# A prologue over 49 tiles with three x buffers, standardising on ScalarE, and edge work in pieces behind each tile

## Chip, cores and metric

One NeuronCore of a Trainium2 chip runs the whole kernel. The metric is the device time of one execution in microseconds. Before the change it is 2818.79 us, the median of three executions (2816.93 to 2820.13).

## What is computed

The input is x (6250 nodes of 256 values) with 200000 edges sorted by destination. The first block normalises each row, multiplies it by W and averages over incoming edges; the second is a graph attention that picks two of four experts for each node, which are two-layer networks.

```python
def _layernorm(x, axis=-1, eps=1e-05):
    m = jnp.mean(x, axis=axis, keepdims=True)
    v = jnp.var(x, axis=axis, keepdims=True)
    return (x - m) / jnp.sqrt(v + eps)
...
        xt = jnp.einsum('ni,oi->no', x, W) + b
        out = jax.ops.segment_sum(xt[src], tgt, num_segments=num_nodes)
        deg = jax.ops.segment_sum(jnp.ones_like(tgt, dtype=x.dtype), tgt, num_segments=num_nodes)
        out = out / (deg + 1.0)[:, None]
...
    edge_index = jnp.stack([src, dst])
    x = x + _L0_gnn_ref(_layernorm(x, axis=-1), L0_gnn_W, L0_gnn_b, edge_index)
    x = x + _L0_ffn_ref(_layernorm(x, axis=-1)[None], ...)[0]
```

## The kernel before

The kernel has four phases. The **prologue** (to about 200 us) turns x into X16, the rows of the first normalised product in a high and a low fp16 half. The main loop (to about 1.1 ms) sums them over the edges by one-hot matmuls, node tile by node tile. The attention loop follows, and then the experts.

In the prologue x is 49 tiles of 128 rows (NT), in seven batches of seven (BT). SyncE loads a batch into one of two buffers of `xb` (line 512), once DVE has released the buffer by `xb_free`. It also loads the edges, stores the packed edge rows ahead of batch 2 (line 507), and copies x to `x_pad` in DRAM behind the last batch (522). Each engine runs an order written out by hand, and semaphores join them:

- DVE, for each batch: `row_stats` of the next batch (bn_stats and bn_aggr, lines 1184 and 1187), reciprocal of the deviation (1269), and then for each tile the standardisation to `xs` (1274) and, three tiles back, `low` (1192), the low half of the product. Behind the seven tiles come one of four steps in counting edge rows (`running_sums`, `row_counts`, `most_passes`, `step_table`) and one part of `compact`. That packs the second edge list (`pack_edges`), merges ten slices into a tail of 256 keys (`push_back`), sorts the tail in 36 stages (`order_back`), counts and unpacks it (`count_back`, `unpack_edges`).
- ACT: `deviations`, a square root for a batch (702); for each tile `keep_turned`, which copies the turned tile out of PSUM (708), and `high`, which writes the high half (714).
- TensorE: `turn_row`, two transposes (892), and `through_W`, the product with W in fp32 (900), one tile behind. A product waits for the `low` four tiles back, which frees its PSUM bank.

After the last tile DVE clears C (1291), casts and hands over the sorted rows; SyncE stores them, GpSimd gathers the first edge rows, and the main loop begins with the matmuls of line 937.

Of the kernel before, what the change touches and what calls it, by code (L numbers as in the profile page):

```python
# [16 lines left out]
P = 128  # L17
# [78 lines left out]
def gnn_moe(nc, x, src, dst, W, b, W_gat, att_src, att_dst, b_gat, ln_g, ln_b, W1, b1, W2, b2, edges, out):  # L96
# [33 lines left out]
    with ExitStack() as ctx:  # L130
# [49 lines left out]
        rstd = sb("rstd", [P, 2, BT], F32)  # L180
        scratch = nc.sbuf_base
# [43 lines left out]
        xb = sb("xb", [P, 2, BT, D], F32, g1)  # L225
# [143 lines left out]
        xb_in = [sem(f"xb_in{h}") for h in range(2)]  # L369
# [51 lines left out]
        xb_free = sem("xb_free")  # L421
# [70 lines left out]
        def _(sp):  # L492
# [9 lines left out]
            for b_ in range(NT // BT):  # L502
                if b_ == 2:
                    sp.wait_ge(rows_packed, 1)
                    shifts = etab.rearrange("(p b c) e -> c p b e", b=EPR // P, c=P // GRAIN)
                    for c in range(P // GRAIN):
                        sp.dma_start(shifts[c], srcn[0:EROWS, c * GRAIN:c * GRAIN + EPR].rearrange("p (b e) -> p b e", e=P)).then_inc(etab_stored, 16)
                if b_ >= 2:
                    sp.wait_ge(xb_free, b_ - 1)
                last_b = b_ == NT // BT - 1  # L510
                full = BT - 1 if last_b else BT
                sp.dma_start(xb[:, b_ % 2, 0:full, :], x_t[:, b_ * BT:b_ * BT + full, :]).then_inc(xb_in[b_ % 2], 16)
                if last_b:
                    sp.dma_start(xb[0:LAST, b_ % 2, BT - 1, :], x[(NT - 1) * P:N, :]).then_inc(xb_in[b_ % 2], 16)
# [180 lines left out]
        def _(act):  # L695
# [19 lines left out]

            deviations(0)
            for t in range(NT):
                if t % BT == 0 and t + BT < NT:
                    deviations(t // BT + 1)
                keep_turned(t)  # L720
                if t >= 1:
                    high(t - 1)
            high(NT - 1)
# [363 lines left out]
        def _(v):  # L1087
# [91 lines left out]
            def row_stats(b_):  # L1179
                if b_ == NT // BT - 1:  # L1180
                    v.wait_ge(xb_in[b_ % 2], 16 * (b_ // 2 + 1) + 16)
                else:
                    v.wait_ge(xb_in[b_ % 2], 16 * (b_ // 2 + 1))
                link(*[vec.bn_stats(stats[:, k, :], xb[:, b_ % 2, k, :]) for k in range(BT)])
# [3 lines left out]
                v.sem_inc(stats_ready, 1)  # L1188

# [22 lines left out]
            def order_back(k):  # L1212

                assert len(SLICES) % 2 == 0
                for j in range(k - 1, -1, -1):
                    n = k * (k - 1) // 2 + k - 1 - j
                    here, there = tails[n % 2], tails[1 - n % 2]
                    if k == 8:
                        cut = lambda t: t.rearrange("p (s a n) -> p s a n", a=2, n=1 << j)
                        link(vec.tensor_tensor(cut(there)[:, :, 0, :], cut(here)[:, :, 0, :], cut(here)[:, :, 1, :], ALU.min),  # L1220
                             vec.tensor_tensor(cut(there)[:, :, 1, :], cut(here)[:, :, 0, :], cut(here)[:, :, 1, :], ALU.max))
                        continue
                    cut = lambda t, d: t.rearrange("p (b d m) -> p d b m", d=2, m=1 << k)[:, d, :, :].rearrange("p b (s a n) -> p b s a n", a=2, n=1 << j)
                    ops_ = []
                    for d in range(2):
                        low_, high_ = cut(here, d)[:, :, :, 0, :], cut(here, d)[:, :, :, 1, :]
                        ops_.append(vec.tensor_tensor(cut(there, d)[:, :, :, d, :], low_, high_, ALU.min))
                        ops_.append(vec.tensor_tensor(cut(there, d)[:, :, :, 1 - d, :], low_, high_, ALU.max))
                    link(*ops_)
# [477 lines left out]
```

## Time and profile before

| | us |
|---|---|
| Median of three executions | 2818.79 |
| Profiled execution, time | 2817.6 |
| Profiled execution, span | 2815.6 |
| TensorE busy | 2444.0 |
| DVE busy | 2186.7 |
| ACT busy | 1638.6 |
| GpSimd busy | 1061.1 |

Busy times are sums over the span of the profiled execution. The engines work side by side, so they don't add up to the span. A wait in the profile is the idle time of an engine in front of an instruction, and behind the arrow stands what ended it.

### The profile page before, as it was taken

To read this page: it belongs to the slowest core of one execution; us is meant where nothing else is said; L and a number is where in the kernel's file an instruction comes from. 1 tells how busy PE (TensorE), PEld (TensorE's weight loads), DVE (VectorE), ACT (ScalarE), POOL (GpSimd) and SP (SyncE) were. 2 spreads that over 40 slices of the span, in tenths; PEclk is the share of its full clock that TensorE was granted. 3 is DMA by queue.
4 is the path that set the end of the run, shared out by engine and by line. 5 is a ranking of instruction groups with operands and counts; after the bars stand their busy time and mean duration, and the time that the engine had idled before them with its cause. 6 is when DMAs were issued, how large, how long until landed. Compare 5 with 4: busy or idle time off the path is not lost. (4 is left out here: it accounts for less than half of the span.)

```text
span 2815.6 us, 77445 instructions
## 1 busy us (share of the span) xinstructions
PE 2444.0 (87%) x26176; PEld 2079.2 (74%) x26176; DVE 2186.7 (78%) x6983; ACT 1638.6 (58%) x2261; POOL 1061.1 (38%) x1388
## 2 busy tenths in 40 slices
PE   3449999999999994788888888888888849999999
PEld 2339999999999994677777777777777726666666
DVE  6768888888888884888888888888888775555556
ACT  2224444444444443777777777777777745455555
POOL 0002222222222221777777777777777500000000
PEclk9769999999999997899999999999999979999999
DMA  4210000000000004121122121112111110000000
GB/s 132 102 49 19 23 24 25 24 23 23 23 23 23 23 23 130 32 36 32 35 35 35 32 36 35 33 35 36 31 36 35 22 68 15 7 15 15 7 15 17
DMA packets 112471, 97.62 MB, mean 35 GB/s; under 512 B 41851, under 2 KB 96027, under 8 KB 112315
## 3 DMA queue, kind: packets, MB, share of 16 engines
q1 hardware_dynamic: 83675, 85.14, 10.2%
q0 software_dynamic: 28768, 12.15, 4.7%
q8 instruction: 13, 0.21, 0.0%
q14 instruction: 15, 0.12, 0.0%
HBM read 79.84 MB, written 23.76 MB: 37 GB/s over the span
## 5 line engine op out<-in xcount | busy, mean ns | idle before, releaser
L684 POOL DMA_INDIRECT rows<-att_table,istage x848 | 845.5, 997 | 282.5 <-issue 282.2
L1013 PE MATMUL PS<-M,S 128*128 128x260 f16 x6784 | 791.6, 277 | 164.7 <-DVE M L1543 164.6
L1013 PEld LDWEIGHTS PS<-M,S 128*128 128x128 f16 x6784 | 657.9, 98 | 279.3 <-issue 172.7
L732 ACT CAST C<-PS 128x392 f16<-128x392 f32 x800 | 402.1, 503 | 471.6 <-PE PS L937 471.6
L945 PE MATMUL PS<-XR,C 128*128 128x257 f16 x2499 | 603.5, 278 | 0.0
L946 PE MATMUL PS<-XR,C 128*128 128x256 f16 x2499 | 590.0, 272 | 0.0
L784 ACT ACTIVATE ST<-lob,minus_node 128x1024 f16<-128x1024 f16 x432 | 460.0, 1135 | 4.2 <-DMA lob<-lo_rows 4.2
L937 PE MATMUL PS<-OHC,Sl 128*128 128x98 f16 x3200 | 420.7, 266 | 2.2 <-DVE OHC L1325 2.2
L789 ACT ACTIVATE ST<-ST 128x4096 f16<-128x4096 f16 x108 | 390.7, 3617 | 0.1
L1323 DVE TENSOR_TENSOR Sl<-iota_four,low 128x512 f16<-128x512 f16 x800 | 336.6, 421 | 36.7 <-DVE mv L1357 16.2
L937 PEld LDWEIGHTS PS<-OHC,Sl 128*128 128x128 f16 x3200 | 312.1, 115 | 13.4 <-issue 2.5
L1497 DVE TENSOR_SCALAR S<-iota_lo,estage 128x512 f16<-128x512 f16 x848 | 294.6, 358 | 0.0
L1325 DVE TENSOR_TENSOR OHC<-iota_key,key 128x392 f16<-128x392 f16 x800 | 284.1, 355 | 0.0
L1058 PE MATMUL PS<-AG,W1h 128*128 (+1 forms) x1248 | 265.9, 369 | 16.8 <-DVEq L1642 14.7
L945 PEld LDWEIGHTS PS<-XR,C 128*128 128x128 f16 x2499 | 259.4, 104 | 23.8
L946 PEld LDWEIGHTS PS<-XR,C 128*128 128x128 f16 x2499 | 254.5, 102 | 21.9
L844 ACT ACTIVATE hh<-PS,b1T,esc 128x512 f32<-128x512 f32 (+1 forms) x208 | 155.3, 752 | 191.4 <-PE PS L1058 182.5
L1070 PE MATMUL PS<-W2h,hh 128*128 128x256 f16 x2352 | 263.2, 273 | 1.5 <-DVE hh L1654 1.5
L1654 DVE SCALAR_TENSOR_TENSOR hh<-hh,esc 128x512 f16<-128x512 f32 (+1 forms) x208 | 145.3, 719 | 152.2 <-ACT hh L848 151.9
L1070 PEld LDWEIGHTS PS<-W2h,hh 128*128 128x128 f16 x2352 | 229.5, 98 | 36.7 <-issue 1.9
L1543 DVE TENSOR_TENSOR M<-vh,Hm 128x2080 f16<-128x2080 f16 x212 | 253.8, 1239 | 3.6
L1058 PEld LDWEIGHTS PS<-AG,W1h 128*128 128x128 f16 x1248 | 116.3, 96 | 152.4 <-issue 17.6
(309 smaller groups left out, 2398.9 us busy)
## 6 DMA issues: line engine op xcount, KB each, us to landing
lob<-lo_rows SPq DMA_DIRECT2D x108, 256.0 KB, 3.3
rows<-att_table,istage POOLq DMA_INDIRECT x848
xin<-x_pad SPq DMA_DIRECT2D x50, 128.0 KB, 2.1
x_next<-xnew SPq DMA_DIRECT2D x50, 128.0 KB, 1.8
XR<-x_next SPq DMA_DIRECT2D x7, 896.0 KB, 11.2
x_pad<-in_x_dram SPq DMA_DIRECT2D x1, 6250.0 KB
out_dram<-XR SPq DMA_DIRECT2D x12, 512.0 KB
W_see<-in_L_ffn_W_dram SPq DMA_DIRECT2D x100, 56.0 KB, 1.9
```

The source lines that it names most:

```text
L684: pool.indirect_dma_start(rows[:, h, k, :], None, atable, bass.IndirectOffsetOnAxis(ap=istage[:, h * BC + k:h * BC + k + 1], axis=0)).then ...
L732: nc.scalar.copy(C[:, h, :, k * CPS * WN:(k + 1) * CPS * WN].rearrange("p a (w r) -> p w a r", r=WN), PS[:, k % 2, 0:CPS * KW].rearrange(" ...
L784: last = nc.scalar.activation(ST[:, h, j, :], lob[:, h, :], ACT.Abs, bias=minus_node[:, j:j + 1])
L789: nc.scalar.activation(flat_st, flat_st, ACT.Relu, bias=1.0, scale=-1.0).then_inc(turned_kept, 1)
L937: last = nc.tensor.matmul(PS[:, k % 2, w * KW:(w + 1) * KW], Sl[:, k % RING, :, w], OHC[:, k % RING, :, w], start=True, stop=True)
L945: nc.tensor.matmul(PS[:, PSY + h, 0:AGW], C[:, h, a, :], X16[:, a, D:2 * D + 1], start=(a == 0), stop=False, skip_group_check=True)
L946: last = nc.tensor.matmul(PS[:, PSY + h, 0:D], C[:, h, a, :], X16[:, a, 0:D], start=False, stop=(a == NHB - 1), skip_group_check=True)
L1013: last = nc.tensor.matmul(PS[:, j, 0:HIV], S[:, h, r, j * P:(j + 1) * P], M[:, h, r, part * HIV:(part + 1) * HIV], start=False, stop=False ...
L1058: last = nc.tensor.matmul(PS[:, c, 0:nt * P], W1h[:, wpart, a, e, c * P:(c + 1) * P], rhs, start=(a == 0 and wpart + xpart == 0), stop=(a ...
L1070: last = nc.tensor.matmul(o, hh[:, e % 2, hpart, c, t * P:(t + 1) * P], W2h[:, wpart, e, c, :], start=(c == 0 and hpart + wpart == 0), sto ...
L1323: vec.tensor_tensor(Sl[:, k % RING, :, :], iota_four[:, :, :], low16[:, k * CPS:(k + 1) * CPS].unsqueeze(1).to_broadcast([P, P, CPS]), ALU ...
L1497: return vec.tensor_scalar(S[:, h, r, :], iota_lo[:, :], estage[:, h, r:r + 1], None, ALU.is_equal)
```

## The change

`xb` gets a third buffer, and SyncE takes batch 3's load, not batch 2's, behind the stores of the edge rows; a buffer is free when its seven tiles are standardised (`xs_ready`), and `xb_free` goes. DVE no longer standardises: `coefficients` computes the reciprocal and minus mean times reciprocal for seven rows, and ACT applies them as scale and bias of an Identity activation (`standard`), two tiles ahead of `keep_turned`. `row_stats` of the next batch moves behind a batch's second `low`, the square root into ACT's fourth tile, and `coefficients` behind the fifth `low`. Every tile of DVE begins with its own `low`, and counting and compaction are cut into pieces, one behind each tile (`pieces_of`). The clear of the last tile's unused rows in xb is dropped. The diff's core:

```diff
+        shift = sb("shift", [P, 2, BT], F32)
...
-        xb = sb("xb", [P, 2, BT, D], F32, g1)
+        xb = sb("xb", [P, 3, BT, D], F32, g1)
...
-                if b_ == 2:
+                if b_ == 3:
                     sp.wait_ge(rows_packed, 1)
                     shifts = etab.rearrange("(p b c) e -> c p b e", b=EPR // P, c=P // GRAIN)
                     for c in range(P // GRAIN):
                         sp.dma_start(shifts[c], srcn[0:EROWS, c * GRAIN:c * GRAIN + EPR].rearrange("p (b e) -> p b e", e=P)).then_inc(etab_stored, 16)
-                if b_ >= 2:
-                    sp.wait_ge(xb_free, b_ - 1)
+                if b_ >= 3:
+                    sp.wait_ge(xs_ready, BT * (b_ - 2))
                 last_b = b_ == NT // BT - 1
                 full = BT - 1 if last_b else BT
-                sp.dma_start(xb[:, b_ % 2, 0:full, :], x_t[:, b_ * BT:b_ * BT + full, :]).then_inc(xb_in[b_ % 2], 16)
+                sp.dma_start(xb[:, b_ % 3, 0:full, :], x_t[:, b_ * BT:b_ * BT + full, :]).then_inc(xb_in[b_ % 3], 16)
...
+            def standard(t):
+                b_, k = t // BT, t % BT
+                if k == 0:
+                    act.wait_ge(coef_ready, b_ + 1)
+                if t >= BT:
+                    act.wait_ge(xs_turned, t - BT + 1)
+                nc.scalar.activation(xs[:, k, :], xb[:, b_ % 3, k, :], ACT.Identity, scale=rstd[:, b_ % 2, k:k + 1],
+                                     bias=shift[:, b_ % 2, k:k + 1]).then_inc(xs_ready, 1)
+
             deviations(0)
+            standard(0)
+            standard(1)
             for t in range(NT):
-                if t % BT == 0 and t + BT < NT:
-                    deviations(t // BT + 1)
                 keep_turned(t)
                 if t >= 1:
                     high(t - 1)
+                if t % BT == 3 and t // BT + 1 < NT // BT:
+                    deviations(t // BT + 1)
+                if t + 2 < NT:
+                    standard(t + 2)
             high(NT - 1)
...
+            def coefficients(b_):
+                v.wait_ge(std_ready, b_ + 1)
+                link(vec.reciprocal(rstd[:, b_ % 2, :], std[:, b_ % 2, :]))
+                link(vec.scalar_tensor_tensor(shift[:, b_ % 2, :], mv[:, b_ % 2, :, 0], -1.0, rstd[:, b_ % 2, :], ALU.mult, ALU.mult))
+                v.sem_inc(coef_ready, 1)
...
-            def pack_edges():
-
-                v.wait_ge(edges2_loaded, 32)
-                link(vec.tensor_scalar(en[:, E1:2 * E1], en[:, E1:2 * E1], (1 << 13) - 1, None, ALU.min),
-                     vec.tensor_scalar(en[:, 0:E1], en[:, 0:E1], N - 1, None, ALU.min))
-                link(vec.tensor_scalar(en[:, E1:2 * E1], en[:, E1:2 * E1], 13, None, ALU.logical_shift_left))
-                link(vec.tensor_tensor(keys_i, keys_i, en[:, E1:2 * E1], ALU.bitwise_or))
-                link(vec.tensor_scalar(keys_i, keys_i, TAGGED, None, ALU.bitwise_or))
+            def pack_edges(part):
+
+                if part == 0:
+                    v.wait_ge(edges2_loaded, 32)
+                    link(vec.tensor_scalar(en[:, E1:2 * E1], en[:, E1:2 * E1], (1 << 13) - 1, None, ALU.min),
+                         vec.tensor_scalar(en[:, 0:E1], en[:, 0:E1], N - 1, None, ALU.min))
+                if part == 1:
+                    link(vec.tensor_scalar(en[:, E1:2 * E1], en[:, E1:2 * E1], 13, None, ALU.logical_shift_left))
+                if part == 2:
+                    link(vec.tensor_tensor(keys_i, keys_i, en[:, E1:2 * E1], ALU.bitwise_or))
+                    link(vec.tensor_scalar(keys_i, keys_i, TAGGED, None, ALU.bitwise_or))
...
-            def order_back(k):
+            def order_back(k, j):
...
-            def compact(b_):
-
-                if b_ == 1:
-                    pack_edges()
-                if 2 <= b_ <= 3:
-                    for n in range(5 * (b_ - 2), 5 * (b_ - 2) + 5):
-                        push_back(n)
-                for k in ((), (), (), (1, 2, 3), (4, 5), (6, 7), (8,))[b_]:
-                    order_back(k)
-                if b_ == NT // BT - 1:
+            def pieces_of(t):
+
+                hops = {1: running_sums, 9: row_counts, 16: most_passes, 23: step_table}
+                if t in hops:
+                    hops[t]()
+                    return
+                if 2 <= t <= 4:
+                    pack_edges(t - 2)
+                if 5 <= t <= 15 and t != 9:
+                    push_back(t - 5 - (t > 9))
+                stages = [(k, j) for k in range(1, 9) for j in range(k - 1, -1, -1)]
+                if 17 <= t <= 35 and t != 23:
+                    first = 2 * (t - 17 - (t > 23))
+                    for k, j in stages[first:first + 2]:
+                        order_back(k, j)
+                if t == 36:
                     count_back()
+                if t == 38:
                     unpack_edges()
 
+            assert NT > 38
             row_stats(0)
-            for b_ in range(NT // BT):
-                if b_ + 1 < NT // BT:
-                    row_stats(b_ + 1)
-                v.wait_ge(std_ready, b_ + 1)
-                link(vec.reciprocal(rstd[:, b_ % 2, :], std[:, b_ % 2, :]))
-                for k in range(BT):
-                    t = b_ * BT + k
-                    if t >= BT:
-                        v.wait_ge(xs_turned, t - BT + 1)
-                    last = vec.tensor_scalar(xs[:, k, :], xb[:, b_ % 2, k, :], mv[:, b_ % 2, k, 0:1], rstd[:, b_ % 2, k:k + 1], ALU.subtract, ALU.mult)
-                    last.then_inc(xs_ready, 1)
-                    if t >= 3:
-                        low(t - 3)
-                v.wait_ge(xs_ready, (b_ + 1) * BT)
-                if b_ == NT // BT - 3:
-                    link(vec.memset(xb[LAST // 32 * 32:P, b_ % 2, BT - 1, :], 0.0))
-                v.sem_inc(xb_free, 1)
-                for at, do in enumerate((running_sums, row_counts, most_passes, step_table)):
-                    if b_ == at:
-                        do()
-                compact(b_)
-            for t in range(NT - 3, NT):
+            coefficients(0)
+            for t in range(NT):
                 low(t)
+                if t % BT == 1 and t // BT + 1 < NT // BT:
+                    row_stats(t // BT + 1)
+                if t % BT == 4 and t // BT + 1 < NT // BT:
+                    coefficients(t // BT + 1)
+                pieces_of(t)
 
```

## Rows read from the trace of the kernel before

**Rows 1.** the page's forty slices of the span, granted TensorE clock

```profile
PEclk9769999999999997899999999999999979999999
```

**Rows 2.** waits, 38 to 180 us: engine, waiting line <- releaser: total, times, longest

```profile
PE PS L892 <- DVE xs L1274: 58.4, 7, 11.8
...
DVE XR L1192 <- ACT XR L714: 30.7, 34, 2.9
```

**Rows 3.** busy time by window: length, engines, clock, DMA share, GB/s

```profile
40.00:178.00 138.00, 75.74 (x315) 59.33 (x315) 98.36 (x371) 39.27 (x104) 1.33 (x1) 0.74 0.27 89
```

**Rows 4.** groups of DVE instructions, 40 to 178 us: busy, mean ns, idle before

```profile
L1274 DVE TENSOR_SCALAR xs<-xb,mv,rstd 128x256 f32<-128x256 f32 x49 | 19.6, 406 | 0.3
...
L1184 DVE BATCH_NORM_STATS2 stats<-xb 128x6 f32<-128x256 f32 x35 | 11.9, 412 | 4.3 <-DMA xb<-in_x_dram 4.2
L1209 DVE TENSOR_TENSOR AG<-AG 128x256 f32<-128x256 f32 x10 | 4.3, 425 | 0.6 <-DVE pcol L1160 0.2 <-DVE info L1170 0.2
```

**Rows 5.** timeline around a batch's end: start, length (us), engine, line, operation

```profile
74.63 2.39 DVE L1184 BATCH_NORM_STATS2 stats<-xb 128x6 f32<-128x256 f32 x7
...
77.79 0.20 DVE L1269 RECIPROCAL rstd<-std 128x7 f32<-128x7 f32 x1 [0.16 <-DVE mv L1187]
...
78.50 0.69 PE L892 MATMUL PS<-identf,xs 128*128 128x128 f32 x2 [8.38 <-DVE xs L1274]
```

**Rows 6.** timeline, the last two tiles of batch 0

```profile
47.88 0.47 ACT L714 ACTIVATE XR<-PS,wsc 128x256 f16<-128x256 f32 x1 [0.35 <-PE PS L900]
47.90 1.03 PE L900 MATMUL PS<-WT,Sl 128*128 128x256 f32 x4
48.26 0.36 ACT L708 COPY Sl<-PS 128x256 f32<-128x256 f32 x1
...
48.99 1.03 PE L900 MATMUL PS<-WT,Sl 128*128 128x256 f32 x4
```

**Rows 7.** windows as in rows 3, the clock changing its level

```profile
52.00:52.50 0.50, 0.00 (x0) 0.00 (x0) 0.00 (x0) 0.00 (x0) 0.00 (x0) 0.67 1.10 387
...
65.50:66.00 0.50, 0.50 (x4) 0.50 (x3) 0.00 (x0) 0.34 (x1) 0.00 (x0) 0.68 0.00 0
```

**Rows 8.** timeline of TensorE at the lower clock

```profile
61.58 1.91 PE L900 MATMUL PS<-WT,Sl 128*128 128x256 f32 x4
...
63.72 1.91 PE L900 MATMUL PS<-WT,Sl 128*128 128x256 f32 x4
```

**Rows 9.** timeline of DVE from batch 5's end to the last low

```profile
148.15 0.22 DVE L1227 TENSOR_TENSOR AG<-AG 128x64 f32<-128x64 f32 x1
...
156.81 0.20 DVE L1269 RECIPROCAL rstd<-std 128x7 f32<-128x7 f32 x1
...
170.21 0.29 DVE L1234 TENSOR_SCALAR AG<-AG 128x256 f32<-128x256 f32 x1
...
176.48 1.26 DVE L1192 SCALAR_TENSOR_TENSOR XR<-PS,wsc,XR 128x256 f16<-128x256 f32 x3
```

**Rows 10.** timeline of the first tiles

```profile
36.62 0.30 ACT L702 ACTIVATE std<-mv,consts 128x7 f32<-128x7 f32 x1 [26.37 <-DVEq L1188]
...
40.53 1.11 PE L892 MATMUL PS<-identf,xs 128*128 128x128 f32 x4 [4.63 <-DVE xs L1274]
...
44.30 0.48 DVE L1192 SCALAR_TENSOR_TENSOR XR<-PS,wsc,XR 128x256 f16<-128x256 f32 x1 [2.86 <-ACT XR L714]
...
46.23 0.48 DVE L1192 SCALAR_TENSOR_TENSOR XR<-PS,wsc,XR 128x256 f16<-128x256 f32 x1 [1.12 <-ACT XR L714]
```

**Rows 11.** timeline, first building matmul of the main loop

```profile
201.82 0.53 PE L937 MATMUL PS<-OHC,Sl 128*128 128x98 f16 x4 [2.21 <-DVE OHC L1325]
```

**Rows 12.** groups of ACT instructions by shape, whole span

```profile
L848 ACT ACTIVATE hh<-hh,esc 128x512 f16<-128x512 f32 x192 | 131.7, 710 | 0.0
...
L702 ACT ACT_TABLE_LOAD x1 | 1.3, 1283 | 0.0
```

**Rows 13.** the page's part 5, a dense matmul of the main loop

```profile
L945 PE MATMUL PS<-XR,C 128*128 128x257 f16 x2499 | 603.5, 278 | 0.0
```

More of the change, by code:

```diff
@@ L367, in gnn_moe @@
         arows_in = [sem(f"arows_in{h}") for h in range(2)]
-        xb_in = [sem(f"xb_in{h}") for h in range(2)]
+        xb_in = [sem(f"xb_in{h}") for h in range(3)]
         see_in = sem("see_in")
@@ L420, in gnn_moe @@
         idx_ready = sem("idx_ready")
-        xb_free = sem("xb_free")
+        coef_ready = sem("coef_ready")
         erows_in = sem("erows_in")
@@ L1180, in row_stats @@
                 if b_ == NT // BT - 1:
-                    v.wait_ge(xb_in[b_ % 2], 16 * (b_ // 2 + 1) + 16)
+                    v.wait_ge(xb_in[b_ % 3], 16 * (b_ // 3 + 1) + 16)
                 else:
-                    v.wait_ge(xb_in[b_ % 2], 16 * (b_ // 2 + 1))
-                link(*[vec.bn_stats(stats[:, k, :], xb[:, b_ % 2, k, :]) for k in range(BT)])
+                    v.wait_ge(xb_in[b_ % 3], 16 * (b_ // 3 + 1))
+                link(*[vec.bn_stats(stats[:, k, :], xb[:, b_ % 3, k, :]) for k in range(BT)])
                 if b_ >= 2:
@@ L1210, in push_back @@
                 link(vec.tensor_tensor(at, at, here, ALU.min))
-            def order_back(k):
+            def order_back(k, j):
                 assert len(SLICES) % 2 == 0
[L1215 to L1229, printed above, removed]
@@ new lines, in order_back @@
+                n = k * (k - 1) // 2 + k - 1 - j
+                here, there = tails[n % 2], tails[1 - n % 2]
+                if k == 8:
+                    cut = lambda t: t.rearrange("p (s a n) -> p s a n", a=2, n=1 << j)
+                    link(vec.tensor_tensor(cut(there)[:, :, 0, :], cut(here)[:, :, 0, :], cut(here)[:, :, 1, :], ALU.min),
+                         vec.tensor_tensor(cut(there)[:, :, 1, :], cut(here)[:, :, 0, :], cut(here)[:, :, 1, :], ALU.max))
+                    return
@@ new lines, in order_back @@
+                cut = lambda t, d: t.rearrange("p (b d m) -> p d b m", d=2, m=1 << k)[:, d, :, :].rearrange("p b (s a n) -> p b s a n", a=2, n=1 << j)
+                parts = []
+                for d in range(2):
+                    low_, high_ = cut(here, d)[:, :, :, 0, :], cut(here, d)[:, :, :, 1, :]
+                    parts.append(vec.tensor_tensor(cut(there, d)[:, :, :, d, :], low_, high_, ALU.min))
+                    parts.append(vec.tensor_tensor(cut(there, d)[:, :, :, 1 - d, :], low_, high_, ALU.max))
@@ L1231, in count_back @@
+                link(*parts)
             def count_back():
@@ L1249, in unpack_edges @@
                 vec.tensor_copy(lohi[:, 0:NB, 0, :], lo_f.rearrange("p (q r) -> p q r", r=BC))
-            def compact(b_):
-                if b_ == 1:
-                    pack_edges()
-                if 2 <= b_ <= 3:
-                    for n in range(5 * (b_ - 2), 5 * (b_ - 2) + 5):
-                        push_back(n)
-                for k in ((), (), (), (1, 2, 3), (4, 5), (6, 7), (8,))[b_]:
-                    order_back(k)
-                if b_ == NT // BT - 1:
+            def pieces_of(t):
+                hops = {1: running_sums, 9: row_counts, 16: most_passes, 23: step_table}
+                if t in hops:
+                    hops[t]()
+                    return
+                if 2 <= t <= 4:
[8 more added lines that the diff above has]
+                if t == 36:
```

2 lines of the change are left out of this document (1 added, 1 removed).

## The prediction

> **What bounds the kernel now.** I read the page's forty slices first. The granted clock is low longest in slices two and three, 70 to 211 us [rows 1]; the dips further on lie at changes of phase that the diff does not touch. The levels are 2.4 and 1.2 GHz. This stretch is the end of the prologue, which runs to about 200 us: 49 tiles of x are standardised, turned, multiplied by W and split into high and low halves, while VectorE (DVE) also prepares the edge lists. The other 2600 us are loops that the diff does not touch. The question is therefore when the prologue ends, and what starts then.
>
> In the list of waits for 38 to 180 us, TensorE waits 58.4 us for `xs` in seven pieces, one for each batch of seven tiles, and DVE waits 30.7 us for the high halves from ScalarE (ACT) [rows 2]. In the same stretch (40 to 178 us) DVE is busy 98.4 us, TensorE 75.7 and ACT 39.3, at a mean clock of 0.74 [rows 3]. DVE is thus the fullest engine, yet idle for 39.6 of 138 us, and ACT is nearly free. The timeline shows why. At the end of batch 1 DVE packs edges, from 74.63 takes the next batch's statistics (to 77.79) and only then makes the next `xs`; TensorE has stood still for 8.38 us when it gets that [rows 5]. It had also stopped at 50.0 (its last matmuls there begin at 48.99) [rows 6] and the clock fell between 52.0 and 52.5; at 61.58 it was at work at the lower level [rows 8], and the clock rose between 65.5 and 66.0 [rows 7]. A tile takes 1.09 us at the higher level (47.90 to 48.99) [rows 6] and 2.14 us at the lower (61.58 to 63.72) [rows 8].
>
> From the last `low` at 177.7 [rows 9] to the first building matmul of the main loop at 201.8 [rows 11] a chain of clears, casts, a store, GpSimd's start-up and a gather runs off. The change leaves it whole, so the gain is how much earlier the last `low` ends.
>
> **The sum for DVE.** Busy now, 98.4 us [rows 3]. The 49 standardisations leave: 19.6 us [rows 4], and with them a 0.3 us clear of xb. `row_stats(1)`, done before 40 us now, enters the stretch: a batch's statistics are 3.2 us (74.63 to 77.79) [rows 5], +3.0 busy. `coefficients` adds one tiny operation for each batch; a reciprocal of seven columns is 0.20 us [rows 5], six in the stretch, +1.2. That is 98.4 - 19.9 + 3.0 + 1.2 = 82.7 us. Small gaps between dependent operations stay: 39.6 idle less 30.7 [rows 2] and 4.2 of waiting for x [rows 4] is 4.7 us. DVE's own time is 87.4 us. Counting and compaction are only cut up, not reduced: thirteen merging stages in 8.66 us (148.15 to 156.81), 0.67 each, and counting plus unpacking 6.27 us (170.21 to 176.48) [rows 9].
>
> **What ACT gains.** One tile there is now high 0.38 (47.88 to 48.26, starts) and keep 0.36 [rows 6]. The standardisation has no row. A 512-column ACTIVATE from SBUF with a scale takes 0.71 us [rows 12], a 256-column one from PSUM 0.47 and a plain copy of 256 columns 0.36 [rows 6]. The new one has 256 columns, a scale and a bias for each partition, so I take 0.48 as nearest, bounds 0.36 and 0.71, and 0.1 of it overlaps the next as in the rows. ACT then needs 0.38 + 0.38 + 0.36 = 1.1 us a tile, up to 1.35 by the upper bound. It becomes as slow as TensorE at its higher level (1.09) and stays ahead of DVE, whose mean is 87.4 / 49 = 1.78. That costs nothing while DVE is behind; where DVE has little to do, ACT sets the pace.
>
> The square root and the new function alternate. A single load of 1.28 us ahead of the first square root serves all seven [rows 12], though copies run between them. If the new function had to be loaded too, it would be two loads at six boundaries, 15 us on ACT, of which DVE's slack would hide part; that is in the range and not in the sum. The Trainium skill (ScalarE: Activation LUTs, Table sets: the hidden batching unit) has identity in every set as filler; by it no load is added, and the copies between the roots agree.
>
> **The start.** Statistics of batch 0 reach ACT at 36.62 [rows 10]. Now a second `row_stats` comes before the first `xs`, and TensorE starts at 40.53 [rows 10]. After: root to 36.9, two small DVE operations to 37.4, one standardisation to 37.95. TensorE starts 2.5 us sooner, and the first two `low`, now at 44.30 and 46.23 [rows 10], come at 41.8 and 43.7.
>
> **Walking through the tiles.** DVE can't wait less than this: 41.8 + 87.4 + 1.5 (the wait for the second `low`) = 130.7. To that come:
> (a) The end. Tiles 39 to 48 give DVE only `low` (0.4 each) and one `coefficients`, and tile 42 can't be standardised before those. Eight tiles then go at 1.13, ACT's pace, instead of 0.4, and the first needs 1.2 for standardise, keep, high: + 7 us.
> (b) Handshakes. After each `row_stats` ACT needs root 0.3, standardise 0.38, keep 0.36, high 0.47, 1.5 us, before the third `low` can run; DVE has one `low` and two pieces for that. After each `coefficients` it needs 1.2 and DVE has one piece. A merging tile's (`order_back`, two stages) piece is 1.33, enough; a slicing tile's (`push_back`) is two operations of 0.42 [rows 4] or 0.8, and tiles 36 to 38 have little. Five places of 0.3: + 1.5 us.
> (c) The clock. ACT waits for the statistics behind `high`, so nothing passes to TensorE while DVE does `low`, 3.2 us of statistics and the piece before. ACT is up to two tiles ahead, so TensorE stands about 2.5 to 4.5 us at each of six boundaries. It fell to the lower level 2.2 us after stopping in the rows, so I let it fall. A cold tile is 2.14 instead of 1.09. In tiles 17 to 35 DVE spends 0.4 + 1.33 = 1.73 a tile and starts 3 tiles behind, which hides three or four cold tiles at no cost. In tiles 5 to 16 DVE spends 1.2: two boundaries of 2.2 us. Behind the unpacking two cold tiles lie bare: 2 us. Together + 6 us, bounds 0 (it doesn't fall) and 15.
> Sum 130.7 + 7 + 1.5 + 6 = 145.2. The last `low`, at 177.7 now, ends 32.5 us sooner.
>
> **DMA and the queues.** SyncE moves the third x load ahead of its wait for the packed rows, 0.9 MB behind the small loads; DVE waits for x 4.2 us in all now [rows 4], and loads after the change are issued some eleven tiles before their use, so this goes. The edge table's four stores are not delayed by the load: they wait for packing. The 6.25 MB copy to `x_pad` is issued behind the last x load, which now hangs on ACT's tile 27, near 95 us, and has 40 us to finish. Nobody waits for it in the prologue. On ACT the wait for `stats_ready` has keep and high queued behind it: that is (b) and (c). What is late next is DVE's work.
>
> **The rivals.** (1) **The clock stays low throughout** (chance 0.17). TensorE's work is only 1.09 us in a tile of 1.73, with short pauses in every tile, a pattern that the prologue has nowhere now; then each of 47 tiles costs 2.14. 44.1 + 47 x 2.14 = 144.7, plus 1.5 us of standing at six boundaries, 154: gain 24 us, 2795. Against it: TensorE fell only after whole pauses of over 2 us. The Trainium skill (TensorE: Matmul & The Clock Gate, A second HAM failure mode: psum-queue depth-cycling) describes just such small pauses making the clock swing; the rows here show falls after long pauses only, so this stays the lesser case.
> (2) **The new wait takes the old one's place** (0.13). ACT in program order stops at the square root and at the coefficients, and both engines idle for most of every boundary: the 3.2 us of statistics plus 1 us of root and coefficients at six boundaries, 25 us, of which three quarters bare: gain 13, about 2806. Against: DVE has pieces behind almost every tile.
> (3) **The end of the prologue is not what starts the loop** (0.04). If GpSimd's start-up before the first gather, within the 24 us, hangs on something else than DVE, no gain, 2818.8. Against: in the code it waits for the store of the rows that DVE casts after the last `low`.
> (4) **Slower** (0.03). The 56 bytes of `shift` and the 7 KB of xb move every later buffer of the main loop; if the operands of its dense matmuls came to lie worse, 2 x 2499 of them [rows 13] pay. It decides from 32.5 / 4998 = 6.5 ns each on some 275; at 12 ns the kernel is 27 us slower, 2846. Nothing in the rows speaks for a dependence on the address.
>
> **How the numbers follow.** The profiled execution has 2817.6 us (span 2815.6), the median of three 2818.8; the gain is taken from the median. Likeliest (0.63): 2818.8 - 32.5 = 2786.3. Its own range is 2777 (the clock never falls, the handshakes are hidden and ACT is at its lower bound: end at 136, gain 42) to 2794 (15 us for the clock or some table loads). The range of 8 in 10 takes in rival 1 and part of rival 2: 2777 to 2802. About 0.2% (5.6 us) is what a measurement here tells from no change. Faster by more: 0.63 + 0.17 + 0.13 = 0.93. Within: 0.04. Slower: 0.03.
>
> **What would show it.** Last `low` near 145 us and the first building matmul 24 us behind it; DVE busy some 83 us from 41 to 145, which is 80% of it; new ACT rows near 0.48; standardisations without table loads; lines waiting for `xs` down to six pieces of some 4 us; the clock below its higher level for a part of every batch; about 1.7 us a tile from 17 to 35. I am wrong if DVE idles over 15 us between tiles 2 and 38, if a cold tile of 2.14 us sets the pace over several batches, or if the main loop's matmuls change.

## The result and the profile after

| | before | after |
|---|---|---|
| Median | 2818.53 us (2816.93 to 2820.13, four executions) | 2790.93 us (2787.8 to 2791.9, four executions) |
| Profiled execution: time, span | 2817.6, 2815.6 us | 2787.8, 2785.8 us |
| Last `low` ends | 177.7 us | 144.6 us |
| First building matmul | 201.8 us | 169.3 us |

The ratio is 0.99, with a 95% interval of 0.9883 to 0.9917: 27.6 us faster, where 32.5 had been forecast. The loop starts 32.5 us sooner (201.82 - 169.30), as forecast to the tenth. That is partly luck: the last `low` ends 33.2 us sooner (177.74 - 144.57), the stretch behind it takes 0.6 us longer, and two errors cancel inside the first of these. Of the 32.5, 2.7 us are missing by the end of the profiled execution (2817.6 - 2787.8 = 29.8).

The page's slices, of after, answer to [rows 1]. In the second and third slice the clock rises from 7 and 6 tenths to 8 and 8. In the two slices around the end of the main loop 7 and 8 have become 5 and 9; all others are as before:

```profile
PE   3769999999999993888888888888888759999999
PEclk9889999999999995999999999999999979999999
```

The waits of all engines from 34 to 165 us, of after (engine, output and line, what ended the wait, then total us, times, longest us), answer to [rows 2]:

```profile
PE PS L906 <- ACT xs L723: 31.6, 13, 4.0
...
DVE XR L1212 <- ACT XR L715: 18.5, 19, 4.5
ACT xs L723 <- DVEq L1208: 15.9, 7, 4.6
ACT XR L715 <- PE PS L914: 11.0, 15, 1.4
```

TensorE's wait for `xs` falls from 58.4 us in seven pieces to 31.6 in thirteen, the longest from 11.8 [rows 2] to 4.0. DVE's wait for the high half falls from 30.7 to 18.5. ACT waits for the coefficients (line 1208 hands them over) once in every batch; that line is new.

The window from 40 to 150 us, of after (length, busy us and count of PE, PEld, DVE, ACT and POOL, granted clock, DMA share, GB/s), answers to [rows 3], and under it are groups of lines of the same kernel, ACT from 38 to 152 us, then DVE from 40 to 150 (busy us, mean ns, idle before it):

```profile
40.00:150.00 110.00, 74.97 (x310) 54.37 (x308) 88.33 (x346) 58.48 (x148) 0.35 (x1) 0.86 0.31 103
```

```profile
L723 ACT ACTIVATE xs<-xb,shift,rstd 128x256 f32<-128x256 f32 x48 | 28.4, 592 | 15.4 <-DVEq L1208 15.4
L715 ACT ACTIVATE XR<-PS,wsc 128x256 f16<-128x256 f32 x49 | 23.3, 475 | 12.3 <-PE PS L914 11.0
L709 ACT COPY Sl<-PS 128x256 f32<-128x256 f32 x49 | 17.6, 360 | 1.0 <-PE PS L906 1.0
L703 ACT ACTIVATE std<-mv,consts 128x7 f32<-128x7 f32 x6 | 1.8, 301 | 17.5 <-DVEq L1202 17.5
...
L1198 DVE BATCH_NORM_STATS2 stats<-xb 128x6 f32<-128x256 f32 x42 | 14.3, 412 | 0.0
```

DVE is busy for 80% of the stretch, where it was 71% [rows 3]. A standardisation takes 0.59 us on ACT, where 0.48 had been taken. No table load stands beside the square roots. The statistics no longer wait for x (4.2 us in [rows 4]).

The start and the end of DVE's walk, from the timeline of after (start us, duration, then the instruction; brackets: idle before it and what ended that), answer to [rows 10] and [rows 9]:

```profile
37.20 1.09 ACT L723 ACTIVATE xs<-xb,shift,rstd 128x256 f32<-128x256 f32 x2 [0.53 <-DVEq L1208]
37.85 1.24 PE L906 MATMUL PS<-identf,xs 128*128 128x128 f32 x4 [2.20 <-ACT xs L723]
...
41.62 0.48 DVE L1212 SCALAR_TENSOR_TENSOR XR<-PS,wsc,XR 128x256 f16<-128x256 f32 x1 [4.51 <-ACT XR L715]
...
43.76 0.48 DVE L1212 SCALAR_TENSOR_TENSOR XR<-PS,wsc,XR 128x256 f16<-128x256 f32 x1 [1.65 <-ACT XR L715]
...
133.53 0.48 DVE L1212 SCALAR_TENSOR_TENSOR XR<-PS,wsc,XR 128x256 f16<-128x256 f32 x1 [1.36 <-ACT XR L715]
135.86 0.48 DVE L1212 SCALAR_TENSOR_TENSOR XR<-PS,wsc,XR 128x256 f16<-128x256 f32 x1 [1.84 <-ACT XR L715]
...
144.09 0.48 DVE L1212 SCALAR_TENSOR_TENSOR XR<-PS,wsc,XR 128x256 f16<-128x256 f32 x1 [0.38 <-ACT XR L715]
145.17 2.67 DVE L1306 MEMSET C<- 128x3136 uint32 x1 [0.60 <-issue]
```

```profile
169.30 0.54 PE L951 MATMUL PS<-OHC,Sl 128*128 128x98 f16 x4 [2.22 <-DVE OHC L1340]
```

TensorE starts at 37.85 instead of 40.53. From the last `low` (144.57) to the building matmul it is 24.7 us, against 24.1 before.

DVE's time from the first `low` (41.6) to the end of the last (144.6) is 103.0 us. It is busy for 83.9 of them; all its waits for the high half after the first are 18.5 - 4.5 = 14.0; the other 5.1 are gaps between dependent operations. The waits divide into 1.65 for the second `low`, 8.0 in nine pieces behind the unpacking (from 133.5 on), and 4.35 in between. Of the prediction's terms: own time 87.4, here 83.9 + 5.1 = 89.0; second `low` 1.5, here 1.65; the end (a) with its two cold tiles (tiles at the lower clock) 7 + 2, here 8.0 with one, the product at 133.40 that takes 1.92 us; handshakes and the clock elsewhere 1.5 + 4, here 4.35. Own time came out 1.6 too small, the waits 2.0 too large.

### The profile page after: what moved, and what is told of

It is laid out like the page before. It is cut to its first block and busy times, and to the rows that moved or that the text cites. A ratio compares the mean times of both kernels' runs of the same rounds, so it can differ in the third digit from the quotient of the medians.

```text
span 2785.8 us, 77477 instructions
## 1 busy us (share of the span) xinstructions
PE 2447.3 (88%) x26176; PEld 2076.6 (75%) x26176; DVE 2175.0 (78%) x6940; ACT 1660.6 (60%) x2310; POOL 1067.4 (38%) x1388
## 5 line engine op out<-in xcount | busy, mean ns | idle before, releaser
L1072 PE MATMUL PS<-AG,W1h 128*128 (+1 forms) x1248 | 267.0, 370 | 17.4 <-DVEq L1657 14.8
L1072 PEld LDWEIGHTS PS<-AG,W1h 128*128 128x128 f16 x1248 | 116.6, 97 | 153.9 <-issue 19.3
```

The costliest lines, as they stand in the source:

```text
L1072: last = nc.tensor.matmul(PS[:, c, 0:nt * P], W1h[:, wpart, a, e, c * P:(c + 1) * P], rhs, start=(a == 0 and wpart + xpart == 0), stop=(a ...
```

## The experiments

Each edit is shown against the changed kernel unless another is named. Last `low` is the end of it in that kernel's profiled execution, waits are those of DVE for the high half, and the clock is the granted one from 38 us to 150 (to 138 for the last four, to 185 for the second). "Building" is the start of the first building matmul. A last `low` comes from one execution each, and c0_change shows that it can lie 5.3 us off in another.

| run | median us | ratio (95%) | last `low` | building | waits | clock |
|---|---|---|---|---|---|---|
| e1_spread_on_dve | 2798.81 | 0.9919 (0.9902 to 0.9936) | 155.7 | 180.1 | 15.2 | 0.82 |
| e2_act_only | 2828.96 | 1.0027 (1.0016 to 1.0037) | 186.0 | 211.4 | 51.5 | 0.75 |
| e3_two_buffers | 2788.77 | 0.9892 (0.9875 to 0.991) | 146.2 | 170.4 | 19.9 | 0.83 |
| e4_filled_waits | 2788.99 | 0.9882 (0.9866 to 0.9899) | 144.0 | 168.2 | 17.4 | 0.97 |
| c0_change | 2790.7 | 0.99 (0.9884 to 0.9917) | 149.9 | 174.4 | 23.9 | 0.80 |
| e7_standard_twice | 2797.18 | 0.9929 (0.9913 to 0.9946) | 153.9 | 179.1 | 27.7 | 0.88 |
| e5_even_pieces | 2781.57 | 0.9871 (0.9855 to 0.9888) | 138.8 | 163.3 | 13.3 | 0.82 |
| e6_even_and_stats | 2780.61 | 0.9866 (0.9849 to 0.9882) | 138.8 | 163.7 | 13.0 | 0.85 |
| e8_paced | 2781.17 | 0.987 (0.9855 to 0.9885) | 138.0 | 163.0 | 12.0 | 0.86 |
| e9_early | 2772.46 | 0.9836 (0.9822 to 0.9849) | 130.6 | 154.7 | 4.9 | 0.89 |
| e10_early_paced | 2772.52 | 0.9837 (0.9824 to 0.9851) | 130.4 | 154.7 | 5.0 | 0.95 |

The first four ran on one chip beside a median of 2820.98 before, the next four beside 2818.3, the last three beside 2818.56.

**e1_spread_on_dve: which part of the change brings the gain?** The change with the standardisation back on DVE, three tiles ahead.

```diff
-                nc.scalar.activation(xs[:, k, :], xb[:, b_ % 3, k, :], ACT.Identity, scale=rstd[:, b_ % 2, k:k + 1],
-                                     bias=shift[:, b_ % 2, k:k + 1]).then_inc(xs_ready, 1)
+                vec.tensor_scalar(xs[:, k, :], xb[:, b_ % 3, k, :], mv[:, b_ % 2, k, 0:1], rstd[:, b_ % 2, k:k + 1], ALU.subtract, ALU.mult).then_inc(xs_ready, 1)
```

> The change with the standardisation back on VectorE (three tiles ahead, behind each low), everything else spread as in the change. Interleaving theory (the gain comes from VectorE's lumps no longer standing in front of the next xs): VectorE has 105.8 us of its own instead of 87.4, the last low ends near 154 instead of 144.6, time about 2800, so some two thirds of the gain stay. Offload theory (the gain is the 20 us of work taken from VectorE): last low at 165 or later, 2811 or more.

The building begins 21.7 us sooner than before (201.8 - 180.1), with none of the 19.6 us of DVE's standardisations moved away. Some two thirds of the 32.5 come from the order of DVE's work alone (with the third buffer, which e3_two_buffers shows to be without effect); moving the standardisation adds the last 11 (180.1 - 169.3). The medians of the same chip say alike: 22.2 us from the kernel before to this one (2820.98 - 2798.81), 10.0 from here to e3_two_buffers. Against the execution of c0_change moving adds only 5.7 (180.1 - 174.4).

What the move takes off DVE is less than the 19.6 us of the standardisations' rows. Between the first and the last `low` DVE is busy for 97.7 us here, with 46 standardisations, and for 83.9 in the changed kernel: 13.8 less, of which 1.0 was put back as the six `shift` operations. That is 0.32 us a standardisation and not 0.41, since operations that follow each other directly overlap, as this line of the kernel before shows, four in 1.38 us:

```profile
40.06 1.38 DVE L1274 TENSOR_SCALAR xs<-xb,mv,rstd 128x256 f32<-128x256 f32 x4
```

**e2_act_only: the other half alone.** The kernel before with its lumps of edge work at the end of each batch, and only the standardisation moved to ACT.

```diff
-                    last = vec.tensor_scalar(xs[:, k, :], xb[:, b_ % 2, k, :], mv[:, b_ % 2, k, 0:1], rstd[:, b_ % 2, k:k + 1], ALU.subtract, ALU.mult)
-                    last.then_inc(xs_ready, 1)
...
+                    standard(t)
+                    standard(t + 1)
+                if t % BT < BT - 2:
+                    standard(t + 2)
```

> The kernel before with the standardisation alone moved to ScalarE; statistics, counting and compaction stay in lumps between the batches, two x buffers. Interleaving theory: TensorE still stands some 8 us for each batch and goes at its own pace within one, so 2813 to 2819. Offload theory: 20 us less on VectorE give most of 20 us, 2803 or less.

Neither had it: it is 8 us slower than before. Its waits from 38 to 180 us:

```profile
PE PS L908 <- ACT xs L724: 60.8, 7, 12.2
DVE XR L1208 <- ACT XR L716: 51.5, 34, 4.5
```

and its timeline at the boundary of a batch:

```profile
76.80 2.39 DVE L1200 BATCH_NORM_STATS2 stats<-xb 128x6 f32<-128x256 f32 x7
...
80.45 1.09 ACT L724 ACTIVATE xs<-xb,shift,rstd 128x256 f32<-128x256 f32 x2 [0.26 <-DVEq L1287]
...
81.10 0.69 PE L908 MATMUL PS<-identf,xs 128*128 128x128 f32 x2 [8.74 <-ACT xs L724]
...
84.04 0.48 DVE L1208 SCALAR_TENSOR_TENSOR XR<-PS,wsc,XR 128x256 f16<-128x256 f32 x1 [2.64 <-ACT XR L716]
```

TensorE stands 8.7 us behind DVE's lump, as before (8.38 in [rows 5]). Only then does ACT begin a batch, and DVE, which has nothing but `low` left inside it, waits for each high half: 51.5 us instead of 30.7. Between the first and the last `low` DVE is busy for 84.04 us instead of 96.95, but for the high halves behind the first it waits 47.0 instead of 27.8, and its small gaps grow by 1.6: -12.9 + 19.2 + 1.6 = 7.9, which is the loss. The work that went away had been done in time that DVE would have waited, and ACT's longer tile adds to it: within a batch and at the higher clock a `low` now starts 1.1 to 1.3 us behind the one before, where it was 1.08.

**e3_two_buffers: the third buffer.** Two buffers, and the edge stores ahead of batch 2's load, as before; the rest of the change stays.

```diff
-        xb = sb("xb", [P, 3, BT, D], F32, g1)
+        xb = sb("xb", [P, 2, BT, D], F32, g1)
...
-                if b_ >= 3:
-                    sp.wait_ge(xs_ready, BT * (b_ - 2))
+                if b_ >= 2:
+                    sp.wait_ge(xs_ready, BT * (b_ - 1))
```

> The change with two x buffers instead of three (the edge stores again ahead of batch 2's load). A load is then issued some four or five tiles before its statistics, 7 us against a landing of 5. If the third buffer hardly matters: 2789 to 2796 and under 3 us of VectorE waiting for x. If it carries part of the gain: 3 us at each of five loads, 2800 or more.

No wait for x comes back, and the time is that of the change (the intervals of the two ratios overlap). The third buffer has no share in the gain: the 4.2 us of waiting [rows 4] go because the statistics are taken behind a batch's second tile and no longer ahead of its first.

**e4_filled_waits: what does the lower clock cost?** Ahead of the turns of two tiles in each batch TensorE gets twenty matmuls that nobody reads.

```diff
+                if t >= BT - 2 and t % BT in (0, BT - 2):
+                    pe.wait_ge(xTs_ready, t - 1)
+                    for _ in range(20):
+                        nc.tensor.matmul(PS[:, t % 2, D:2 * D], iota_lo[:, 0:P], iota_lo[:, 0:D], start=True, stop=True)
```

> The change with twenty extra fp16 matmuls (128x256, on constants, into free columns) in front of the turns of tiles 5 and 7 of each batch, where TensorE waits for ScalarE; their results are not used. If the lower clock after these waits costs what VectorE waits for high between the start and the end: the clock stays up, those waits shrink, the last low comes 3 to 5 us sooner, about 2787. If the lower clock is hidden behind VectorE: clock up, but time within 2 us of the change, 2791; if the extra matmuls are themselves late, slower.

The clock rises to 0.97, and the last `low` ends at 144.0 instead of 144.6. The 0.6 us are not yet what the lower clock costs, because the extra matmuls cost something themselves. Ahead of tile 47, where DVE has nothing but `low`, twenty of them take TensorE 2.35 us from 137.61 on, and the next `low` waits for them:

```profile
138.32 0.48 DVE L1216 SCALAR_TENSOR_TENSOR XR<-PS,wsc,XR 128x256 f16<-128x256 f32 x1 [0.64 <-ACT XR L715]
141.59 0.48 DVE L1216 SCALAR_TENSOR_TENSOR XR<-PS,wsc,XR 128x256 f16<-128x256 f32 x1 [2.78 <-ACT XR L715]
```

So the waits have to be taken by stretch. From the third `low` to the end of the unpacking the clock here is 0.98 to 1.00 and DVE waits 1.4 us, where it waited 4.3 in the changed kernel: the lower clock cost that execution some 3.0 us there. Behind it one cold tile stays in both (waits of 1.84 us instead of some 0.7), 1.1 more.

**c0_change: the same kernel once more.** No edit.

> The change itself once more, beside the three that follow: 2790 to 2793, last low near 144.6.

Its median is the same, but its profiled execution has the last `low` at 149.9, 5.3 us later than the first, and takes 2793.2 us against 2787.8. The code is the same and DVE is busy for 83.9 us in both; what differs first is the clock, which falls sooner here and rises later. From 53 to 65 us, in steps of 3, the changed kernel's first execution has

```profile
53.00:56.00 3.00, 1.72 (x5) 1.50 (x6) 2.74 (x6) 1.98 (x5) 0.00 (x0) 0.64 0.18 62
56.00:59.00 3.00, 3.00 (x15) 2.11 (x14) 1.98 (x6) 1.33 (x3) 0.00 (x0) 0.50 0.00 0
59.00:62.00 3.00, 3.00 (x14) 2.44 (x13) 1.15 (x3) 1.72 (x5) 0.00 (x0) 0.73 0.00 0
62.00:65.00 3.00, 1.92 (x9) 1.03 (x7) 2.88 (x10) 1.11 (x3) 0.00 (x0) 1.00 0.00 0
```

and this one

```profile
53.00:56.00 3.00, 1.95 (x6) 1.50 (x6) 2.74 (x6) 1.98 (x5) 0.00 (x0) 0.50 0.10 32
56.00:59.00 3.00, 3.00 (x15) 2.34 (x14) 1.76 (x5) 1.33 (x3) 0.00 (x0) 0.50 0.00 0
59.00:62.00 3.00, 3.00 (x10) 2.22 (x10) 1.15 (x3) 1.26 (x4) 0.00 (x0) 0.50 0.00 0
62.00:65.00 3.00, 2.69 (x12) 1.96 (x10) 2.46 (x8) 1.66 (x4) 0.00 (x0) 0.83 0.00 0
```

The same pause of TensorE is followed by a stretch at 1.2 GHz that lasts longer in the second, and DVE waits 5.4 us more in all (23.9 against 18.5). From the third `low` to the end of the unpacking DVE waits 9.5 us here, 8.2 more than the 1.4 (1.36) of the filled waits, and in the last tiles 0.5 more than the first execution. With the one cold tile there, term (c) comes to some 4 us in the first execution and some 10 in this one; both are estimates from one execution of e4_filled_waits.

**e7_standard_twice: is ACT the bound?** Against e3_two_buffers: each standardisation also goes to a buffer that nobody reads, 49 x 0.5 = 24.5 us more on ACT.

```diff
+                nc.scalar.activation(xs_two[:, t % 3, :], xb[:, b_ % 2, k, :], ACT.Identity, scale=rstd[:, b_ % 2, k:k + 1],
+                                     bias=shift[:, b_ % 2, k:k + 1])
```

> The change with two x buffers (which alone changed nothing) and each standardisation done twice on ScalarE, the first into a spare tile: 0.5 us more for each of 49 tiles, 24.5 us of ScalarE in all. If ScalarE is hidden while VectorE is behind and sets the pace only in the last ten tiles and the short-pieced ones: last low 6 to 11 us later. If ScalarE is on the path throughout: 20 to 25 us later. If it never is: under 2.

It costs 8.4 us (2797.18 - 2788.77) of the 24.5, on another chip than e3_two_buffers; the last `low` is 7.7 later. ACT's time is hidden for the larger part, but not wholly.

**e5_even_pieces: the pieces dealt evenly.** The change puts one piece behind each tile and none behind tiles 39 to 48. Here a queue of the same pieces, each with its cost from the trace, is spread over tiles 2 to 47, and the unpacking is cut in five.

```diff
+                left = sum(q[0] for q in queue) + sum(extra(a) for a in range(t, last_t + 1))
+                room = left / (last_t + 1 - t) - extra(t)
+                while queue and (t == last_t or queue[0][0] / 2 < room):
+                    cost, do, args = queue.pop(0)
+                    do(*args)
+                    room -= cost
```

> The change with the same pieces dealt out by their measured cost over tiles 2 to 47, the unpacking cut in five; statistics still seven at once. If VectorE's own work is the bound and the idle end (8 us of waiting for high in the last ten tiles) is the uneven dealing: last low near 136, 8 us sooner than the change, 2783. If the end of the change is bound by ScalarE or TensorE whatever VectorE does: within 2 us of the change. If short pauses in each tile bring the clock down for good, 2.14 us a tile: last low at 150 or later.

Most of the tail's bare waits go, and DVE's waits fall from 18.5 us to 13.3: last `low` 138.8, 5.7 us sooner than in the change's first execution and 11 sooner than in its second; in the medians 9.1 us (2790.7 - 2781.57).

**e6_even_and_stats: the statistics spread as well.** Against e5_even_pieces: one `bn_stats` behind each `low`, two batches ahead, and only `bn_aggr` at the old place.

```diff
+                if t >= 2 and (t - 2) // BT + 2 < NT // BT:
+                    row_stats((t - 2) // BT + 2, [(t - 2) % BT])
...
+                    finish_stats(t // BT + 1)
```

> As the one with dealt pieces, and the bn_stats of the next batch taken one behind each low instead of seven at once, so that no lump of over 2 us is left. If the long waits at the boundaries cost what VectorE then waits for high: last low near 133.5 (41.6 + 89 of work and gaps + 1.7 + under 2), 2781, and the clock at its higher level nearly all the time with TensorE's pauses short. If short pauses bring the clock down: mean clock under 0.7, last low at 145 or later.

Nothing gained: TensorE still pauses once in each batch. Its waits from 38 to 140 us say where the pause went:

```profile
ACT xs L723 <- DVEq L1211: 17.9, 6, 4.6
...
DVE XR L1215 <- ACT XR L715: 13.0, 14, 4.5
ACT std L703 <- DVEq L1205: 5.2, 6, 2.4
```

ACT's wait for the statistics shrinks from 16.5 us (e5_even_pieces) to 5.2, its wait for the coefficients grows from 9.8 to 17.9. They come behind DVE's fifth `low`, and ACT, up to four tiles ahead by the PSUM ring, wants them sooner.

**e8_paced: ACT held to DVE's pace.** Against e6_even_and_stats, as is **e9_early**: statistics and square root one tile sooner, coefficients two. **e10_early_paced** has both edits, of which the first belongs to e8_paced and the second to e9_early.

```diff
+                if t >= 4:
+                    act.wait_ge(lo_done, t - 3)
```

```diff
-                if t % BT == 3 and t // BT + 1 < NT // BT:
+                if t % BT == 2 and t // BT + 1 < NT // BT:
                     deviations(t // BT + 1)
...
-                if t >= 2 and (t - 2) // BT + 2 < NT // BT:
-                    row_stats((t - 2) // BT + 2, [(t - 2) % BT])
-                if t % BT == 1 and t // BT + 1 < NT // BT:
...
+                if t >= 1 and (t - 1) // BT + 2 < NT // BT:
+                    row_stats((t - 1) // BT + 2, [(t - 1) % BT])
+                if t % BT == 0 and t // BT + 1 < NT // BT:
...
                     finish_stats(t // BT + 1)
-                if t % BT == 4 and t // BT + 1 < NT // BT:
+                if t % BT == 2 and t // BT + 1 < NT // BT:
                     coefficients(t // BT + 1)
```

> The version with even pieces and spread statistics, and ScalarE may standardise tile t only when the last low half stored is no further back than tile t-4. TensorE's pauses of 1.8 to 3.8 us, once in a batch, should turn into some 0.6 us in every tile. Theory (VectorE's chain sets the end, the granted clock costs little by itself): last low half within 2 us of the unpaced version's 138.9, the time within 0.1% of its 2780.6; VectorE's waits for the high half 8 to 15 us. Rival (short pauses in every tile hold the clock at its low level, and a tile at the low level takes longer than VectorE's pace of 1.8 us): granted clock near 0.5 from 42 to 138, last low half at 145 or later, 2787 or more.

> The version with even pieces and spread statistics, with the statistics finished one tile earlier and the coefficients two tiles earlier in each batch. If ScalarE's once-a-batch wait for the coefficients (18.4 us in all) is what makes VectorE wait later, that wait goes to under 6 us, VectorE's waits for the high half fall from 13.0 to under 8, the last low half comes 4 to 6 us earlier, at 133 to 135, and the time is 2775 to 2777. Rival: VectorE waits because ScalarE and TensorE need longer than VectorE in the tiles where the clock is low, and coefficients that come earlier only move the waits: last low half 137 to 140, 2779 to 2782.

> Both: coefficients two tiles earlier and the pace of ScalarE bound to VectorE's. Theory: as the version with the early coefficients alone, last low half 133 to 137, 2775 to 2779. Rival (the clock stays low under a short pause in every tile): granted clock near 0.5, last low half 145 or later, 2787 or more.

e9_early, waits from 38 to 140 us:

```profile
PE PS L906 <- ACT xs L723: 21.1, 8, 4.1
ACT std L703 <- DVEq L1205: 19.9, 6, 4.8
...
DVE XR L1215 <- ACT XR L715: 4.9, 3, 4.5
```

TensorE and ACT still pause (TensorE 21.1 us against 25.4 in e6_even_and_stats, ACT 19.9 for the statistics), but DVE waits only for its first high half (4.5) and 0.4 us beside. The last `low` ends at 130.6, the median is 2772.46: sooner than had been expected (133 to 135), since no wait was left. Which of the three shifts brought it was not separated. The prologue is now DVE's own work and nothing else, and this version beats both kernels: 46 us under the one before.

e8_paced moved nothing, because its bound held ACT only three times; it tests little. e10_early_paced does, with these waits from 38 to 140 us and this window:

```profile
PE PS L908 <- ACT xs L725: 22.3, 22, 2.2
ACT xs L725 <- DVE XR L1217: 15.9, 24, 1.4
```

```profile
60.00:80.00 20.00, 15.24 (x69) 9.93 (x68) 18.53 (x68) 14.03 (x35) 0.00 (x0) 1.00 0.24 77
80.00:100.00 20.00, 14.22 (x66) 9.01 (x64) 18.72 (x98) 12.87 (x33) 0.00 (x0) 1.00 0.48 176
```

TensorE waits as long for `xs` as in e9_early (22.3 us against 21.1) but in 22 short pieces, and the clock stays at 2.4 GHz from 60 to 120 us (from 100 on it is 1.00 too); e9_early has 0.86, 0.83 and 0.91 in the three stretches. Rival 1 of the prediction, in which short pauses in every tile hold the clock down, is refuted here. And the time is the same as with the clock at 0.89: a lower clock that DVE does not have to wait for costs nothing.

## Why the prediction came out as it did

**The bound.** Right. DVE's chain ends the prologue, and the 24 us behind it (24.7) move as a whole.

**DVE's own time, 87.4.** 89.0; busy 83.9 against 82.7, gaps 5.1 against 4.7. The sum took off 19.6 us for the standardisations, though e1_spread_on_dve shows that the move frees only some 0.32 us for each of them, 15.7 for 49. Of these 3.9 us the busy time is over by only 1.2; what made up for the rest was not looked for, so that this term is right partly by luck. The gaps were carried over from before, but the cut pieces have more ends, as in these rows of after's timeline:

```profile
79.39 0.42 DVE L1232 TENSOR_TENSOR AG<-AG 128x256 f32<-128x256 f32 x1 [0.16 <-DVE mv L1201]
...
83.82 0.23 DVE L1249 TENSOR_TENSOR AG<-AG 128x64 f32<-128x64 f32 x1 [0.16 <-DVE shift L1207]
```

A piece starts 0.16 us late behind the statistics and behind the coefficients. e9_early, where hardly anything but the first high half is waited for, needs 130.6 - 41.7 = 88.9, with 0.4 of waiting in it: nearly the same.

**The standardisation on ACT.** Mis-sized: 0.592 us against 0.48, inside its bounds (0.36 and 0.71). The three forms on ACT stand in the groups of lines above: a plain copy 360 ns, with a scale for each partition 475, with scale and bias 592. The steps are 115 and 117, so it looks as if each operand read for each partition added as much, but the three also differ in where they read and write (PSUM or SBUF, f32 or f16), and no run separates this. The prediction had stopped at a row with one such operand. The kernel before has a row with both, at other widths (groups of ACT instructions by shape, whole span):

```profile
L844 ACT ACTIVATE hh<-PS,b1T,esc 128x512 f32<-128x512 f32 x192 | 148.4, 777 | 182.5 <-PE PS L1058 182.5
...
L844 ACT ACTIVATE hh<-PS,b1T,esc 128x128 f32<-128x128 f32 x16 | 6.9, 461 | 8.9 <-PE PS L1070 8.9
```

On the straight line between the two, 256 columns take 461 + 128 x 316 / 384 = 566 ns, an estimate within 5% of the 592. The Trainium skill (ScalarE: Activation LUTs, What ACT_TABLE_LOAD costs) puts an ACTIVATE at 186 ns plus 0.833 a column and 93 for each such operand; the estimate by it is 186 + 213 + 186 = 585, and this trace agrees with 592; its step for one operand, 93, is smaller than the 115 and 117 between the rows. ACT's tile is then 0.50 + 0.38 + 0.36 = 1.24, not 1.1, which is the tail's pace: its `low` at 135.86 and the one six tiles on at 143.22 are 7.36 us apart, 1.23 each, against 1.13. It was worth little, as e7_standard_twice shows: 24.5 us more on ACT cost 8.4, so the missing 5.4 (49 x 0.11) cost some 2, an estimate in proportion.

**The start.** TensorE 2.7 us sooner (2.5 forecast), first two `low` at 41.62 and 43.76 (41.8 and 43.7).

**Term (a), the end.** Right: 8.0 with one cold tile, against 7 + 2 with two. e5_even_pieces shows that most of it could be bought off.

**Terms (b) and (c), handshakes and clock.** The mechanism was there, TensorE pausing at the boundaries and working on at 1.2 GHz, but not as described: not six pauses of 4 us, but thirteen, one for the statistics and one for the coefficients in each batch. Term (b) was 1.5, and 1.4 us are left of it in e4_filled_waits, with the clock up. The size of (c) was 6, with bounds of 0 and 15; e4_filled_waits and c0_change put it at some 4 in one execution of the kernel and some 10 in another. The profiled execution of the result happens to be the cheaper one.

**Two errors that cancel.** In the first execution own time was 1.6 larger and the waits 2.0 smaller than in the sum, hence 144.6 against 145.2. That is luck: in the execution of c0_change the waits are 19.3 us (23.9 - 4.5), 3.3 larger than in the sum, and the last `low` ends at 149.9. The three executions of the result that were not profiled took 2790.8 to 2791.9 us, between these two (2787.8 and 2793.2).

**From 32.5 at the loop's start to 27.6 in the median.** This is the part that the sum had no term for; it took the gain at the loop's start for the gain at the end. 2.2 us of it are the profiled execution, which is faster than its median by 3.1 (2790.93 - 2787.8), where before's is by 0.9 (2818.53 - 2817.6). In the profiled pair the gain is 32.1 us at the last dense matmul of the main loop, 31.4 at the first expert matmul and 29.8 at the end. Which step in the later phases takes these 2.7 us is not settled: with the same code behind the prologue, the time from the last building matmul to the end was 1748.2 us (e3_two_buffers) to 1752.0 (e4_filled_waits) in the runs, 1748.3 before and 1750.6 after, so it is within what executions differ by.

**DMA.** The wait for x did go, but not by the third buffer, which I had offered beside the later statistics as if they were one (e3_two_buffers).

**The rivals.** (1), the clock low throughout: refuted by e10_early_paced. (2), the new wait in the old one's place: in part true on TensorE (31.6 of 58.4 us remain) and ACT, but little of it reached DVE. It is whole in e2_act_only, which keeps the lumps: there it cost more than the move saved. (3): refuted, the loop's start followed the last `low` in every run, by 24.1 to 25.4 us. (4): nothing in the later phases changed beyond the 2.7 us above; the dense matmul of the main loop takes 278 ns in after, as before [rows 13].

## What to carry to other kernels

The engine that ends a stretch is idle while its successors' results come back, so ask where its other work stands, not only how much it is: reordering alone brought some two thirds here, and taking its standardisations off it without reordering made the kernel slower. What a move frees is not the sum of the moved rows either: operations that follow each other directly overlap, and 0.41 us in the row was 0.32 in the engine's busy time. Once such an engine is fed, find every place where a partner runs ahead and meets a value that comes late, and produce that value as early as its inputs allow: coefficients two tiles and statistics one tile earlier were worth 8 us, where spreading the cause of the neighbouring wait was worth nothing. Price a moved operation from a row that reads the same operands, even if it has another width. And when idle time is filled to hold the clock up, ask what the filling costs where nothing hides it.

## What was not expected

- The same kernel's prologue ends at 144.6 or 149.9 us, and the two executions part where TensorE stays longer at 1.2 GHz around the same pause. Here one profile did not fix the clock's term better than 5 us.
- Moving 49 operations off the engine that bounds a stretch can cost 8 us (e2_act_only).
- TensorE waited 22.3 us for `xs` in 22 pieces of at most 2.2 us in e10_early_paced, at a mean clock of 0.95, and 21.1 us in eight pieces of up to 4.1 us in e9_early, at 0.89.
